# Output products of an expert: high and low weights side by side in one product

### What is the reference?

```python
E = 16; TOP_K = 2; D = 256; F = 1024
cap = math.ceil(T / E * TOP_K)                     # 256 of 2048 tokens
topk_score, topk_ids = jax.lax.top_k(scores.T, cap)
xin = h[topk_ids]
up = jnp.einsum('ecd,efd->ecf', xin, up_w) + up_b[:, None, :]
g = jnp.einsum('ecd,efd->ecf', xin, gw) + gb[:, None, :]
eo = jax.nn.silu(g) * up
eo = jnp.einsum('ecf,edf->ecd', eo, down_w) + down_b[:, None, :]
flat = (eo * topk_score[..., None]).reshape(-1, Dm)
out = jnp.zeros_like(h).at[topk_ids.reshape(-1)].add(flat)
```

### What does the change do?

The two halves of a token's output go to a bank of twice the width. The high part of the hidden units meets high and low weights in one product of 512 columns, whose halves stay apart; the low part of the units meets the high weights in a product of 256 columns, added to the first half. VectorE adds bias and second half, then the first half, in two operations where there was one.

```diff
--- before.py
+++ after.py
@@ -1250,12 +1250,13 @@
         tr = ctx.enter_context(nc.psum_tensor("trE", [P, 512], F32))
         gps = [ctx.enter_context(nc.psum_tensor(f"gps{i}", [P, CAP], F32)) for i in range(2)]
         ups = [ctx.enter_context(nc.psum_tensor(f"ups{i}", [P, CAP], F32)) for i in range(2)]
-        ops = [ctx.enter_context(nc.psum_tensor(f"ops{i}", [P, D], F32)) for i in range(2)]
+        ops = [ctx.enter_context(nc.psum_tensor(f"ops{i}", [P, 2, D], F32)) for i in range(2)]
         w_in, x_in, db_in, scattered = two("w_inE"), [sem(f"x_inE{i}") for i in range(3)], two("db_inE"), two("scattered")
         w_high, w_low = sem("w_highE"), sem("w_lowE")
         x_T, x_high, x_low, x_used = sem("x_TE"), sem("x_highE"), sem("x_lowE"), sem("x_usedE")
         g_done, u_done, s_ready, h_ready = sem("g_doneE"), sem("u_doneE"), sem("s_readyE"), sem("h_readyE")
         h_high, h_low, o_done, t_ready, o_ready = sem("h_highE"), sem("h_lowE"), sem("o_doneE"), sem("t_readyE"), sem("o_readyE")
+        b_ready = sem("b_readyE")
         block = ctx.enter_context(nc.Block())
         TERMS = ((0, 0), (1, 0), (0, 1))
         out = h["out"].rearrange("b s d -> (b s) d")
@@ -1323,10 +1324,8 @@
 
             def down(e, f, ft):
                 k, at = e % 2, DOWN0 + ft * D
-                for i, (w, x) in enumerate(TERMS):
-                    last = nc.tensor.matmul(ops[f][:, :], hid[:, x, ft, f * P:(f + 1) * P], wt[k][:, w, at:at + D],
-                                            start=(ft == 0 and i == 0), stop=(ft == FT - 1 and i == len(TERMS) - 1))
-                return last
+                nc.tensor.matmul(ops[f][:, :, :], hid[:, 0, ft, f * P:(f + 1) * P], wt[k][:, :, at:at + D], start=(ft == 0), stop=False)
+                return nc.tensor.matmul(ops[f][:, 0, :], hid[:, 1, ft, f * P:(f + 1) * P], wt[k][:, 0, at:at + D], start=False, stop=(ft == FT - 1))
 
             tokens(0)
             for e in range(E_):
@@ -1420,7 +1419,10 @@
                 if e >= 2:
                     dve.wait_ge(scattered[k], 32 * (e // 2))
                 for f in range(2):
-                    nc.vector.tensor_tensor(out=tmp[:, f, :], in0=ops[f][:, :], in1=db[k][:, :], op=ALU.add).then_inc(t_ready, 1)
+                    nc.vector.tensor_tensor(out=tmp[:, f, :], in0=ops[f][:, 1, :], in1=db[k][:, :], op=ALU.add).then_inc(b_ready, 1)
+                for f in range(2):
+                    dve.wait_ge(b_ready, 2 * e + f + 1)
+                    nc.vector.tensor_tensor(out=tmp[:, f, :], in0=ops[f][:, 0, :], in1=tmp[:, f, :], op=ALU.add).then_inc(t_ready, 1)
                 for f in range(2):
                     dve.wait_ge(t_ready, 2 * e + f + 1)
                     nc.vector.tensor_scalar(out=so[:, k, f, :], in0=tmp[:, f, :], scalar1=xg[e % 3][:, f, D + e:D + e + 1], scalar2=h["tg"][:, 1:2],
```

### Where does the old version spend its time?

The page is one execution under the profiler, slowest core; times in us unless marked ns, Lnnn a source line. Parts: engine busy times, 40 slices in busy tenths (PEclk is TensorE's granted clock), DMA queues, the critical chain, the costliest instruction groups (busy, mean ns, idle before and its releaser), DMA issues. The chain is left out here.

```text
span 827.3 us, 10745 instructions
## 1 busy us (share of the span) xinstructions
PE 641.7 (78%) x3430; PEld 462.2 (56%) x3430; DVE 641.8 (78%) x2496; ACT 348.1 (42%) x527; POOL 115.5 (14%) x100
## 2 busy tenths in 40 slices
PE   1896856666666703843999986999999999999993
PEld 1333212332222201443656554999999999999993
DVE  8538599999999998859677851678788788778771
ACT  0437755542223304501311100566666666566651
POOL 5000500000000000001000010122333322222321
PEclk9997787988888955967999999999999999999997
DMA  9000411041000006040430001466666655566321
GB/s 346 11 1 0 157 27 28 0 157 27 27 25 0 0 0 254 1 185 1 115 146 26 27 19 57 182 196 231 228 232 209 200 189 185 185 212 233 119 22 18
DMA packets 28872, 88.56 MB, mean 107 GB/s; under 512 B 5392, under 2 KB 17936, under 8 KB 21776
## 3 DMA queue, kind: packets, MB, share of 16 engines
q1 hardware_dynamic: 22384, 77.06, 25.1%
q0 software_dynamic: 6144, 8.65, 5.5%
q10 hardware_dynamic: 288, 2.16, 0.7%
HBM read 73.92 MB, written 13.94 MB: 106 GB/s over the span
## 5 line engine op out<-in xcount | busy, mean ns | idle before, releaser
L1320 PE MATMUL ups<-xgT,wt 128*128 128x256 f32 x768 | 117.9, 290 | 4.8 <-DVE xgT L1400 1.4
L1320 PE MATMUL gps<-xgT,wt 128*128 128x256 f32 x768 | 113.1, 283 | 0.0
L1320 PEld LDWEIGHTS ups<-xgT,wt 128*128 128x128 f32 x768 | 100.8, 191 | 13.2 <-DVE xgT L1400 6.2
L1367 ACT ACTIVATE silE<-gps,bT 128x256 f32<-128x256 f32 x128 | 60.9, 476 | 106.4 <-PE gps L1320 106.4
L1320 PEld LDWEIGHTS gps<-xgT,wt 128*128 128x128 f32 x768 | 101.4, 191 | 0.0
L1327 PE MATMUL ops<-wt,hidE 128*128 128x256 f32 x768 | 97.8, 284 | 0.0
L1408 DVE SCALAR_TENSOR_TENSOR hidden_full<-ups,bT,silE 128x256 f32<-128x256 f32 x128 | 61.7, 482 | 42.6 <-ACT silE L1367 40.2
L1327 PEld LDWEIGHTS ops<-wt,hidE 128*128 128x128 f32 x768 | 93.7, 190 | 0.0
L412 DVE TENSOR_TENSOR_SCAN rows<-upper,entry_ring,dist 128x33 f32<-128x33 f32 x286 | 79.4, 278 | 12.3 <-DMA dist<-distances 7.8
L1293 POOL DMA_INDIRECT out_x<-so,ids x32 | 55.8, 1745 | 207.8 <-DVE so L1426 202.9
L1395 DVE TENSOR_TENSOR wt<-wn,wt 128x1024 fp32r<-128x1024 f32 x48 | 58.0, 1222 | 10.7 <-ACT wt L1356 10.7
(11 more groups left out here) (297 smaller groups left out, 1074.8 us busy)
## 6 DMA issues: line engine op xcount, KB each, us to landing
wn<-w_experts SPq DMA_DIRECT2D x27, 1024.0 KB, 7.1
raw<-w_experts SPq DMA_DIRECT2D x21, 1024.0 KB, 7.1
dist<-distances SPq DMA_DIRECT2D x17, 264.0 KB
X<-x SPq DMA_DIRECT2D x4, 512.0 KB, 6.0
C_early<-in_C SPq DMA_DIRECT2D x1, 2048.0 KB, 12.7
CT<-in_CT SPq DMA_DIRECT2D x1, 2048.0 KB, 17.6
C<-in_C SPq DMA_DIRECT2D x1, 2048.0 KB, 14.0
spanD<-spans SPq DMA_DIRECT2D x1, 2048.0 KB, 7.2
```

The source lines that it names most:

```text
L1320: last = nc.tensor.matmul(ps[ft % 2][:, :], wt[k][:, w, at:at + P], xgT[k][:, x, kc * CAP:(kc + 1) * CAP], start=(kc == 0 and i == 0), sto ...
L1367: nc.scalar.activation(sil[:, ft % 2, :], gps[ft % 2][:, :], ACT.Silu, bias=bT[:, 1, n:n + 1]).then_inc(s_ready, 1)
```

### How fast was the old version?

| what | before |
|---|---|
| median of 3 runs | 828.73 us (828.03 to 829.56) |
| time of the profiled execution | 829.13 us |
| its span | 827.3 us |
| TensorE busy | 641.7 us, 78% |
| VectorE busy | 641.8 us, 78% |
| ScalarE busy | 348.1 us, 42% |
| output products (L1327), 768 | 97.8 us busy, 284 ns for one by itself |
| granted clock, 560 to 800 us | 1.00 |

### Did it help?

The edit cost 0.62% of the run time.

| | before | after |
|---|---|---|
| median of 4 runs each | 829.14 us (828.03 to 829.80) | 834.45 us (832.71 to 835.04) |
| ratio to before | | 1.0062, 95% interval 1.0043 to 1.0081 |
| profiled execution, time / span | 829.13 / 827.3 us | 832.71 / 830.9 us |
| TensorE busy | 641.7 us | 632.2 us |
| VectorE busy | 641.8 us | 653.0 us |

The kernel is 5.3 us slower, though TensorE's busy time is down. The two last lines of the table are differences of start times in the timelines (536.67, 796.11 and 819.45 us before; 535.19, 798.60 and 823.14 us after). Experts are counted from 0. Fourteen experts cost 3.97 us more, the last expert with the tail 1.20 us more, together 5.17 us.

What follows compares the result with a forecast made beforehand. No single engine was taken as full; TensorE waits for VectorE at two places per expert. 4.5 us for 14 experts plus 1.1 us for the last made 5.6 us more: 834.3 us, range 831.3 to 838.0.

Steps and rivals of the forecast that it cites:

- The sum of 5.6 us: Whole kernel: 4.5 us more over 14 experts plus 1.1 us more in the last expert with the tail.
- TensorE is held 0.66 us longer in the middle of an expert: Middle of each expert: two more VectorE additions, 0.66 us, stand before the hidden tile that TensorE's products wait for.
- part of it is won back: Later in each expert: VectorE's 0.46 us idle before a weight piece absorbs delay; TensorE's next 0.34 us wait vanishes, net 0.32 us.
- the saving on TensorE is lost in fifteen experts: End of each expert but the last: the saved product time merely lengthens TensorE's wait for VectorE's tokens.
- The size of that saving: Output products: 16 of 48 go, no column fewer; 0.107 of 0.12 us each is columns, so about 0.2 us per expert returns.
- The tail: After the last product: 0.66 us more of additions; with 0.66 us in the last expert's middle, less 0.2 us, 1.1 us.
- The way to a faster kernel: Output products: weight load sets the pace, 256 fewer give 6.1 us, VectorE's idle hides additions: about 823.3 us; faster 0.06.

### Why was the prediction right?

**Main cause.** Predicted were 834.3 us, in a range of 831.3 to 838.0 us. The change is 5.3 us slower (829.14 to 834.45 us, ratio 1.0062, interval 1.0043 to 1.0081) because two more additions of VectorE per expert, 0.66 us of its queue, stand in front of the third hidden tile, and the products of the fifth tile wait for that tile; in the tail the same 0.66 us follow the last product with nothing beside them. With these additions put alone into the kernel before, its products untouched, 14 experts took 4.00 us more and the last one with the tail 1.31 us more (the whole change: 3.97 and 1.20 us). With the products of the change alone they took 0.04 us more and 0.11 us less. With the whole change, but VectorE's scaling of the output (0.73 us) moved from in front of that hidden tile to a later idle place of its queue, the kernel took 828.85 us against 828.86 us before (interval of the ratio 0.9986 to 1.0011); in the one trace there is, of the slowest of its ten executions (831.63 us), 14 experts took 0.62 us more and the last one with the tail 0.57 us more.

**That the total came within 0.2 us is partly luck.** The sum of 5.6 us was 0.3 us more than the measured difference, and the 828.73 us that it was added to were 0.4 us less than the median before when the two kernels were compared (829.14 us).

**That TensorE is held 0.66 us longer in the middle of an expert: right.** The distance from the fourth tile's first product to the fifth's grew from 1.50 to 2.17 us. VectorE was busy only about 15.4 us of 19 in this stage before the change; by its busy time alone the additions would have looked free. What decides is that they stand in front of an operation which TensorE waits for.

**That part of it is won back: right, the size off by a little.** The prediction said that VectorE would catch up in its idle time before a weight piece (0.46 us), so that TensorE's next wait of 0.34 us would vanish. Measured, 0.38 us came back (distances of 1.72 and 1.54 us became 1.45 and 1.43 us): the term was the loss of one wait, and the small delay in the tile after it went as well. Net 0.28 us per expert instead of 0.32, 3.97 us for fourteen instead of 4.5 us. With the last expert's 0.1 us in the other direction (below), this is the difference between the predicted sum of 5.6 us and the 5.17 us that the trace shows.

**That the saving on TensorE is lost in fifteen experts: right.** The wait for the next expert's tokens took it: this wait of the weight loads grew from 6.2 to 9.5 us over 16 experts, while the distance from an expert's last tile to the next expert stayed at about 7.85 us. With a third of the output products left out, 1.9 us per expert, it grew to 29.6 us, and the experts at full clock were no shorter (18.49 to 18.57 us). The Trainium skill says in Perfetto Trace Analysis, section Optimization Strategies, that where the matmul engine waits for others, the engines that block the critical path are the ones to optimize; the trace here agrees: of the 1.9 us of products taken from each expert, 1.56 us came back as waiting for VectorE's tokens and 0.29 us as waiting for VectorE's low part of the hidden units.

**The size of that saving: the mis-sized term.** The prediction took 0.107 us of the 0.12 us of a product for its 256 columns and the rest as a cost per product, and so expected about 0.2 us per expert. The output products of the last expert went from 5.77 to 5.66 us, 0.11 us less: a product of 512 columns took 0.23 to 0.24 us, nearly twice the 0.12 us of one of 256. The time went nearly by columns, and joining two products saved little. The cost that the prediction took as fixed for each product, 0.013 us, is 0.007 us by the last expert (0.11 us for 16 products fewer). The Trainium skill, TensorE: Matmul & The Clock Gate, section Back-to-back issue gap, gives 262 and 518 cycles for the gap of a single product of 256 and of 512 columns, an estimate of 0.109 and 0.216 us at 2.4 GHz; the measured 0.12 and 0.235 us, with a weight load for each product, are both about a tenth longer and stand in nearly the same ratio (1.96, and 1.98 by the figures of the Trainium skill).

**The tail: right.** The second pair of additions stands after the last product with 0.66 us. With 0.66 us in the middle of the last expert as well, and less the 0.11 us of its products, that makes 1.21 us; measured were 1.20 us more against 1.1 us predicted.

**The way to a faster kernel: it did not come about.** The prediction named as the strongest case for a faster kernel, at about 823.3 us, that the weight load and not the columns sets the pace of the products. The saving was 0.11 us per expert and not 0.4 us, and it was on the path in the last expert alone; VectorE's idle time did not hide the additions either, as it gave back 0.38 us of 0.67 us.

What stays open: with the products of the change alone the median of ten runs was 829.71 us, 0.85 us above before (ratio 1.0010, interval 1.0000 to 1.0019), where 829.0 us had been expected. Its one trace, of an execution of 828.49 us, does not contain this excess. It may lie ahead of expert 1: the first expert's first product started between 515.07 and 518.01 us in the traces of the six kernels, though no change touches what runs up to there. With the additions alone the median rose by 6.1 us (interval 5.1 to 8.6 us) where the trace shows 5.3 us. The effects of a few tenths of a us given here rest on one trace of each kernel.

### What carries over to other kernels?

An operation moved to an engine with idle time is not free: find what stands behind it in that engine's queue and who waits for it, and where the idle time lies. The same additions cost 5.3 us in front of a hidden tile and in the tail; once the queue in front of that tile was as short as before, 1.2 us were left in the trace and nothing in the median. And before work is taken from TensorE, see what its next group waits for: here the saving turned into waiting, and a larger saving into a lower clock.

### What did the runs show of the hardware?

Less work on TensorE made the kernel slower. With a third of the output products left out, it waited about 1.66 us before the first product of each expert, and in 3 of 15 such starts the granted clock then stood at about 0.58 and then 0.66 over some 4 us, at a cost of 1.5 us each, 4.5 us together, more than the 1.9 us that the shorter last expert won; with the waits of up to 0.9 us before and after the change no expert but the first showed this. The Trainium skill, TensorE: Matmul & The Clock Gate, section What's actually happening, says that a gate sets the clock to 1.2 or 2.4 GHz by how busy the engine has been of late; the trace agrees with the two levels, with products of 256 columns about 0.21 us apart (1.28 us for six) against 0.12 us (0.72 us for six). Not every start with the same wait fell, so a trace of one execution does not show how many will.

The first expert, which always starts after a wait, varied in the same way: 19.85 us before, 19.86 us after, but 21.07 us with the products of the change alone and 21.17 us with its additions alone, in one execution each; the granted clock from 520 to 523 us was 1.00 in the first two and 0.85 and 0.65 in the others. Differences of about 1 us between whole runs of this kernel can come from there, and from what lies ahead of it; the lengths of experts 1 to 14 in the trace are the better measure for a small effect, where the granted clock stays at 1.00.
